# A post-norm attention and ternary FFN layer on eight cores: another front end, another order of the two batches, other engines for the subtraction, the row additions and the weights

## What was changed

- The loads that the first matmuls need (Wq, Wk and the first half of the first batch, transposed) are laid out together on the host as `lead` and come in two transfers of 384 KB. The other transfers are laid out per partition and put in another order; identity, mask, bv and b1 come in one transfer (`consts`).
- The q and k bias is loaded as one row, spread over the partitions by a matmul with ones, and copied from PSUM by ScalarE. Before, a transfer wrote it 128 times.
- GpSimd subtracts the head maximum for all eight tiles (before: five of the eight).
- The two batches go through the attention side by side, and all of the attention of batch 1 is issued on TensorE ahead of `ffn1(0)`.
- x + bo and x1 + b2 are made in place by accumulating transfers that GpSimd issues (before: 128 x 1024 additions on GpSimd). The separate buffer `res2` goes, and so does the addition of epsilon to the variance: three more numbers in the statistics stand for it.
- The ternary weights are made on ScalarE: scale by the inverse mean and add a rounding constant, then subtract it and take the sign. Before, ScalarE made the sign ahead of the mean, and VectorE compared and multiplied.
- VectorE copies the high part of the odd chunks of h in both batches (before: in batch 1 alone).

```diff
...
         QK = [(0, 1, 2, 3), (4, 5, 6, 7)]
-        G = (0, 6)
-        KV = (1, 7)
+        G = (0, 4)
+        KV = (1, 5)
         M = [(KV[b], G[b]) for b in range(NB)]
-        QT = [(2, 3), (0, 1)]
-        O = [(4, 5), (6, 7)]
-        GAMMA = (6, 2)
+        QT = [(2, 3), (6, 7)]
+        O = QT
+        GAMMA = (3, 7)
         XT = [(0, 1), (6, 7)]
         F1 = (2, 3, 4, 5)
-        F2 = [(0, 1, 5, 0), (6, 7, 1, 2)]
...
-            return f % 2 if b == 1 else 0
+            return f % 2
...
-            return int(f % 2 == 1 and f < NF - 1 or (b, f) == (0, NF - 2))
+            return int(f % 2 == 1 and f < NF - 1)
...
-                load(wqk[:, c, 0:D], wqk_src[:, c, 0:D], s_w[f"wq{c}"])
-                load(xt[0][:, c, 0:S // 2], xt_src[0][:, c, 0:S // 2], s_xt[c])
-            load(wqk[:, :, D:2 * D], wqk_src[:, :, D:2 * D], s_w["wk"])
-            load(xt[0][:, :, S // 2:S], xt_src[0][:, :, S // 2:S], s_xt_rest)
-            load(bqk_rows[:, :], bqk.to_broadcast([P, 2 * D]), s_w["bqk"])
-            load(xt[1][:, :, :], xt_src[1], s_xt_second)
-            for c in range(2):
-                load(w1[:, c, :], w1_src[:, c, :], s_w[f"w1_{c}"])
+                load(lead_sb[:, c, :], lead[:, c, :], s_lead[c])
+            load(xt_rest[:, :, :], x_rest, s_xt_rest)
+            load(xt_second[:, :, :], x_second, s_xt_second)
+            load(w1[:, 0, :], w1_t[:, 0, :], s_w["w1_0"])
             load(xs[0][:, :, :], x[0].rearrange("(p j) c -> p j c", j=NJ), s_x[0])
-            load(wv[:, :, :], wv_t.rearrange("(c p) n -> p c n", p=P), s_w["wv"])
-            load(bv_col[:, :], bv, s_w["bv"])
-            load(mask[:, :], mask_c, s_w["mask"])
-            load(ident[:, :], ident_c, s_w["ident"])
+            load(w1[:, 1, :], w1_t[:, 1, :], s_w["w1_1"])
+            load(wvo[:, :, :, :], wvo_t, s_w["wvo"])
+            for half in range(2):
+                rows = slice(half * NF // 2, (half + 1) * NF // 2)
+                load(w2[:, rows, :], w2_t[:, rows, :], s_w[f"w2_{half}"])
             load(xs[1][:, :, :], x[1].rearrange("(p j) c -> p j c", j=NJ), s_x[1])
-            for c in range(2):
-                half = slice(c * NF // 2, (c + 1) * NF // 2)
-                load(w2[:, half, :], w2_src[:, half, :], s_w[f"w2_{c}"])
-            load(wo[:, :, :], wo_t.rearrange("(c p) n -> p c n", p=P), s_w["wo"])
-            load(bo_rows[:, :], bo.to_broadcast([P, D]), s_w["bo"])
-            load(b2_rows[:, :], b2.to_broadcast([P, D]), s_w["b2"])
-            load(b1_col[:, :], b1, s_w["b1"])
...
+            def x_cols(b, j, c):
...
+            def qk_part(b, j, c):
+                if b == 1 and j == NJ - 1 and c == 0:
+                    pe.wait_ge(bias_ready, 1)
+                part = mm(ps[:, QK[b][j], :], x_cols(b, j, c), lead_sb[:, c, 0:2 * D], c == 0, c == ND - 1)
+                if c == ND - 1:
+                    part.then_inc(qk_done, 1)
...
-                for j in tiles:
+                for j in range(NJ):
+                    if c == 0:
+                        pe.wait_ge(exp_done, NJ * b + j + 1)
                     last = mm(ps[:, G[b], c * D:(c + 1) * D], xs[b][:, j, c * P:(c + 1) * P],
                               qk_exp[b][:, j, D:2 * D], j == 0, j == NJ - 1)
...
-                mm(ps[:, GAMMA[i], 0:2], ones[:, :], wsum[:, i, :], True, True).then_inc(w_total, 1)
+                pe.wait_ge(qk_added, (NJ, NB * NJ)[i])
+                for c in range(2):
+                    last = mm(ps[:, GAMMA[i], 0:1], ones[:, :], wsum[:, i, c:c + 1], c == 0, c == 1)
+                last.then_inc(w_total, 1)
...
-                    pe.wait_ge(qt_ready, NB * ND)
-                if b == 0 and j == NJ - 1:
-                    pe.wait_ge(r2_done, 1)
-                if b == 1 and j == 0:
-                    pe.wait_ge(x1lo_ready, NB * ND)
-                if b == 1 and j >= 2:
-                    pe.wait_ge(r2_done, NJ)
+                    pe.wait_ge(x1lo_ready, j + 1)
+                else:
+                    pe.wait_ge(r2_done, j + 1)
...
-            for half in (slice(0, D), slice(D, 2 * D)):
+            pe.wait_ge(s_w["bqk"], 16)
+            mm(ps[:, BIAS, :], ones[0:1, :], bqk_row[:, :], True, True).then_inc(bias_done, 1)
+            for c in range(ND):
+                pe.wait_ge(s_lead[c], 16)
+                for j in range(NJ // 2):
+                    qk_part(0, j, c)
+            pe.wait_ge(s_xt_rest, 16)
+            for j in range(NJ // 2, NJ):
                 for c in range(ND):
...
+                    qk_part(0, j, c)
+            pe.wait_ge(s_xt_second, 16)
             for j in range(NJ - 1):
                 for c in range(ND):
-                    qk_second(j, c)
-            g_half(0, 0, range(1))
+                    qk_part(1, j, c)
             k_total(0)
-            g_half(0, 0, range(1, NJ))
+            for c in range(ND):
+                qk_part(1, NJ - 1, c)
+            weight_total(0)
+            g_half(0, 0)
             g_half(0, 1)
-            for c in range(ND):
-                qk_second(NJ - 1, c, slice(0, D))
+            g_half(1, 0)
             kv_product(0)
+            k_total(1)
+            g_half(1, 1)
             q_transpose(0)
-            weight_total(0)
-            qk_second(NJ - 1, 0, slice(D, 2 * D))
             m_product(0)
-            qk_second(NJ - 1, 1, slice(D, 2 * D))
+            weight_total(1)
+            kv_product(1)
             o_product(0)
-            g_half(1, 0)
-            k_total(1)
-            weight_total(1)
-            g_half(1, 1)
+            q_transpose(1)
+            m_product(1)
+            o_product(1)
             x1_transpose(0)
-            kv_product(1)
             ffn1(0, (0, 1))
             for f in range(2, NF):
                 ffn1(0, (f,))
-                if f == 2:
-                    m_product(1)
-                if f == 4:
-                    q_transpose(1)
-                if f == 6:
-                    o_product(1)
...
-            ffn2(0, 2, range(2))
             x1_transpose(1)
-            ffn2(0, 2, range(2, NF))
+            ffn2(0, 2)
...
+            act.dma_start(bqk_row[:, :], bqk).then_inc(s_w["bqk"], 16)
+            act.dma_start(const_cols[:, :], consts).then_inc(s_w["consts"], 16)
+            act.dma_start(bo_b2_rows[:, :, :].rearrange("p a d -> p (a d)"), bo_b2.to_broadcast([P, 2 * D])).then_inc(s_w["bo_b2"], 16)
...
-            def half_of(i, c):
+            def sums(i, c):
...
-                return w[:, half, :], wq[:, half, :]
-            def signs(i, c):
-                w, wq = half_of(i, c)
                 act.wait_ge(s_w[f"w{i + 1}_{c}"], 16)
-                nc.scalar.activation(wq, w, ACT.Sign).then_inc(w_sign, 1)
-            def sums(i, c):
-                w, _ = half_of(i, c)
-                act.wait_ge(w_sign, 2 * i + c + 1)
-                nc.scalar.activation(w, w, ACT.Abs, accum_out=wsum[:, i, c:c + 1]).then_inc(w_abs, 1)
+                nc.scalar.activation(wq[:, half, :], w[:, half, :], ACT.Abs, accum_out=wsum[:, i, c:c + 1]).then_inc(w_abs, 1)
+            def w_round(i, half):
+                w = (w1, w2)[i]
+                act.wait_ge(w_inverse, i + 1)
+                act.wait_ge(w_abs, 2 * i + 2)
+                act.wait_ge(const_set, 3)
+                nc.scalar.activation(w_part(w, i, half), w_part(w, i, half), ACT.Identity, scale=w_inv[:, i:i + 1],
+                                     bias=rounder[:, 0:1]).then_inc(w_rounded, 1)
+            def w_clip(i, half):
+                w, wq = ((w1, w1q), (w2, w2q))[i]
+                act.wait_ge(w_rounded, 2 * i + half + 1)
+                nc.scalar.activation(w_part(wq, i, half), w_part(w, i, half), ACT.Sign, bias=rounder[:, 1:2]).then_inc(w_quant, 1)
...
+            act.wait_ge(bias_done, 1)
+            nc.scalar.copy(bqk_rows[:, :], ps[:, BIAS, :]).then_inc(bias_ready, 1)
             exp_tile(0, 0)
-            signs(0, 0)
             exp_tile(0, 1)
             sums(0, 0)
             exp_tile(0, 2)
-            signs(0, 1)
+            exp_tile(0, 3)
             sums(0, 1)
-            exp_tile(0, 3)
             exp_tile(1, 0)
+            exp_tile(1, 1)
             k_sum_out(0)
-            exp_tile(1, 1)
             exp_tile(1, 2)
-            signs(1, 0)
+            sums(1, 0)
+            exp_tile(1, 3)
             gt_out(0)
-            sums(1, 0)
+            sums(1, 1)
+            w_round(0, 0)
+            w_clip(0, 0)
+            k_sum_out(1)
+            gt_out(1)
             qt_out(0)
             m_out(0)
-            signs(1, 1)
-            exp_tile(1, 3)
-            sums(1, 1)
-            k_sum_out(1)
+            w_round(0, 1)
+            w_clip(0, 1)
+            w_round(1, 0)
+            w_clip(1, 0)
+            qt_out(1)
+            m_out(1)
+            w_round(1, 1)
             normalise1(0)
-            gt_out(1)
+            w_clip(1, 1)
             x1_high(0)
-            act.wait_ge(s_w["b1"], 16)
```

(181 more changed lines are left out.)

198 lines of the change are left out of this document (84 added, 114 removed).

## The program it belongs to

```python
q, k, v = proj(Wq, bq), proj(Wk, bk), proj(Wv, bv)           # x @ W.T + b, split in 16 heads
kern = lambda t: jnp.exp(t - jnp.max(t, axis=-1, keepdims=True))   # max over the 16 features of a head
q_kern, k_kern = kern(q), kern(k)
kv = jnp.einsum('bhsd,bhse->bhde', k_kern, v)
denom = jnp.einsum('bhqd,bhd->bhq', q_kern, jnp.sum(k_kern, axis=2)) + 1e-06
y = jnp.einsum('bhqd,bhde->bhqe', q_kern, kv) / denom[..., None]
x = layernorm(x + (y.transpose(0, 2, 1, 3).reshape(b, s, e) @ Wo.T + bo))
quantize = lambda W: jnp.clip(jnp.round(W / (jnp.mean(jnp.abs(W)) + 1e-05)), -1.0, 1.0)
h = jax.nn.relu(x @ quantize(W1).T + b1)
out = layernorm(x + (h @ quantize(W2).T + b2))
```

## Baseline

| | before |
|---|---|
| median of 3 runs | 92.39 us |
| lowest and highest of the 3 | 91.72 and 95.05 us |
| the profiled execution: span of its slowest core (core 5) | 93.8 us |
| spans of its eight cores | 87.4 to 93.8 us |
| busy on core 5: TensorE, VectorE, ScalarE, GpSimd | 81.9, 67.8, 44.3, 42.7 us |
| mean granted TensorE clock, core 5, core 0, core 1 | 0.838, 0.915, 0.968 |

### Profiler output for the unedited kernel

One profiled execution on the slowest core, in us unless ns is written; L12 is line 12 of the kernel. 1 busy time (PEld: TensorE's weight loads), 2 busy tenths in 40 slices (PEclk: granted clock), 3 DMA queues, 4 the chain that ended last, 5 costly groups with the idle time before them and its releaser, 6 DMA issues.

```text
span 93.8 us, 1115 instructions; the slowest of 8 cores (87.4 to 93.8 us)
## 1 busy us (share of the span) xinstructions
PE 81.9 (87%) x372; PEld 65.7 (70%) x372; DVE 67.8 (72%) x128; ACT 44.3 (47%) x76; POOL 42.7 (46%) x48
## 2 busy tenths in 40 slices
PE   5758999928999999999579999999999999999900
PEld 5625444315787778887468898889998889999800
DVE  0000299998999985869999999986568688975560
ACT  5000026992815474253408989436044989422220
POOL 1000004288319008869990551873943955044330
PEclk9999999986588888888888888888888888888888
DMA  1699999999720000000000000000000000006211
GB/s 48 97 246 163 259 335 350 242 234 279 189 52 0 0 7 0 3 0 0 0 0 0 0 0 3 7 0 0 0 3 0 0 0 0 0 7 247 86 59 56
DMA packets 5302, 6.97 MB, mean 74 GB/s; under 512 B 816, under 2 KB 4272, under 8 KB 5296
## 3 DMA queue, kind: packets, MB, share of 16 engines
q1 hardware_dynamic: 5296, 6.90, 27.6%
HBM read 5.85 MB, written 1.05 MB: 73 GB/s over the span
## 4 chain that ended last, share of the span: by engine, by line
PE 48%; DVE 16%; POOL 12%; issue 9%; DMA 8%; SPq 3%; POOLq 1%; DVEq 0%
PE ps L253 46%; DMA bqk_rows<-bqk 8%; POOL k_tok L787 5%; DVE w1q L651 4%; DVE xs L682 3%; DVE qk_max L580 3%; POOL xs L790 3%; SPq L208 3%; DVE qk_pre L575 3%; POOL qk_pre L774 2%; DVE qk_pre L584 1%; POOL rstd L813 1%; PE ps L333 1%; PE ps L302 1%; POOLq L41 1%
## 5 line engine op out<-in xcount | busy, mean ns | idle before, releaser
L253 PE MATMUL ps<-wqk,xt 128*128 128x512 f32 (+1 forms) x40 | 16.0, 541 | 1.9 <-DMA xt<-x_t 1.6
L253 PE MATMUL ps<-w2q,h_hi 128*128 128x256 f32 x64 | 17.3, 306 | 0.0
L253 PE MATMUL ps<-w2q,h_lo 128*128 128x256 f32 x64 | 17.2, 305 | 0.0
L774 POOL TENSOR_TENSOR qk_pre<-qk_pre,qk_max 128x512 f32<-128x512 f32 x5 | 5.3, 1058 | 21.4 <-DVE qk_max L580 21.4
L253 PEld LDWEIGHTS ps<-w2q,h_hi 128*128 128x128 f32 x64 | 14.1, 220 | 0.1
L253 PEld LDWEIGHTS ps<-w2q,h_lo 128*128 128x128 f32 x64 | 14.1, 220 | 0.1
L575 DVE TENSOR_TENSOR qk_pre<-ps,bqk_rows 128x512 f32<-128x512 f32 x8 | 5.5, 684 | 11.6 <-DMA bqk_rows<-bqk 11.2
L821 POOL TENSOR_TENSOR h_lo<-h_full,h_hi 128x512 fp32r<-128x512 f32 x7 | 10.2, 1454 | 8.1 <-ACT h_full L521 6.1
L253 PEld LDWEIGHTS ps<-wqk,xt 128*128 128x128 f32 x40 | 7.7, 202 | 8.7 <-issue 5.8
L253 PE MATMUL ps<-x_hi,w1q 128*128 128x512 f32 x32 | 11.5, 454 | 1.7 <-DVE thr L640 1.7
L520 ACT ACTIVATE h_hi<-ps,b_col 128x512 fp32r<-128x512 f32 x12 | 8.4, 703 | 9.3 <-PE ps L253 9.2
(11 more groups left out here) (65 smaller groups left out, 132.2 us busy)
## 6 DMA issues: line engine op xcount, KB each, us to landing
w<-w_t SPq DMA_DIRECT2D x4, 512.0 KB, 11.9
xs<-x SPq DMA_DIRECT2D x2, 512.0 KB, 12.1
xt<-x_t SPq DMA_DIRECT2D x1, 512.0 KB, 9.1
out<-res SPq DMA_DIRECT2D x1, 512.0 KB, 3.0
out<-res SPq DMA_DIRECT2D x4, 128.0 KB, 1.8
wqk<-wqk_t SPq DMA_DIRECT2D x2, 128.0 KB, 3.5
xt<-x_t SPq DMA_DIRECT2D x2, 128.0 KB, 3.7
wqk<-wqk_t SPq DMA_DIRECT2D x1, 256.0 KB, 4.9
```

Of the source, the lines that this page charges most:

```text
L253: return nc.tensor.matmul(dst, lhs, rhs, start=start, stop=stop)
L774: nc.gpsimd.tensor_tensor(heads(qk_pre[:, j, :]), heads(qk_pre[:, j, :]), qk_max[:, j, :].unsqueeze(2).to_broadcast([P, 2 * HEADS, HD]), A ...
```

## A guess before measuring

TensorE was taken to bound the kernel from the first q and k product to the last FFN product. Gains of 2.5 (head), 2.5 (gap) and 0.5 us (clock), less 1 us: 4.5 off 92.4, thus 88.0 us, range 84.3 to 91.8.

## Measured

Change in run time: +1.0%.

| | before | after |
|---|---|---|
| median | 92.39 us (17 runs, 91.72 to 95.05) | 93.56 us (17 runs, 92.81 to 95.30) |
| ratio after to before | | 1.010, 95% interval 1.006 to 1.014 |
| profiled execution: span of the slowest core | 93.8 us (core 5) | 92.1 us (core 4); time of this execution 93.93 us |
| spans of the eight cores | 87.4 to 93.8 us | 89.3 to 92.1 us |
| first matmul of the FFN, over the eight cores | 44.5 to 48.3 us | 46.1 to 47.8 us |

The kernel got 1% slower. VectorE has 11.7 us less to do, and still the end did not come earlier. The two slowest cores differ in clock: core 5 before had a mean granted clock of 0.838, core 4 after 0.951.

A forecast was written before the change was run, and what follows sets the result against it.

The forecast's parts named there:

- The head: Start of the kernel: with bias as one row and fewer transfers, VectorE starts at about 7.5 us, not 11.2; 2.5 us won.
- The gap ahead of the FFN: Core 0, 40 to 47.5 us: attention tail of batch 1 fills TensorE's 3.3 us idle, quantisation leaves VectorE; 2.5 us won.
- The clock: Ahead of the FFN: the granted clock, which fell to 0.64 after the idle stretch, stays up; 0.5 us won.
- 1 us for new waits: Deduction for new waits and matmuls, such as the bias matmul and the short wait for transposed x1: 1 us lost.
- The risk that was named: Ahead of the FFN: late accumulating transfers or GpSimd chain idle TensorE 6 us more, giving 94.5 us; slower had chance 0.08.

The follow-up runs named there:

- the order alone: Changed kernel with only the splits of h of batch 0 put ahead of the layer norm of batch 1: 98.13 us, unedited 99.29 us.

## Review

### Why the prediction was wrong

Forecast were 88.0 us, between 84.3 and 91.8, and faster with a chance of 0.78. Measured were 93.56 us against 92.39 us: slower by 1%, and outside the range.

**The main cause.** The change moved about 4.7 us of TensorE's work (on a full-clock core of the kernel before: 0.67 us for the M product, 0.79 us for the q transposes, 3.27 us for the attention product of batch 1) from between the chunks of the first FFN product to ahead of it. At full clock the front end took this in nearly for free: the FFN starts at 47.0 us on average where it started at 46.6 us. But the stretch from there to the end, which should have got 4.7 us shorter, went from 43.0 to 43.5 us. Without the moved work the first FFN product runs through in 7.7 us, the splits of h into a high and a low part are late behind the layer norm of batch 1, and TensorE waits 3.1 us for low parts; on seven of the eight cores it then runs at half its clock for a while; and then it waits 1.4 us more, because the third tile of the second product shares a PSUM bank with the transposed x1 (bank 6; the kernel before had that tile in bank 5). With the splits put ahead of the layer norm and that tile put back into bank 5 (the fourth stays in 7), and nothing else changed, the kernel took 94.7 us where the changed kernel took 99.3 us and the kernel before 97.2 us in the same rounds. At full clock the stretch from the first FFN matmul to the end then took 38.6 to 38.8 us, which is the 43.0 us of before less the 4.7 us that were moved, within 0.5 us.

**The ledger of the slowest core (core 4 after).** Stops inside the FFN: 0.58 + 0.58 + 1.89 + 1.39 = 4.4 us. Half clock: 22 matmuls from 59.95 to 64.81 us take 4.9 us, at the full-clock pace of 0.12 us they would take 2.6 us; with 0.5 us more for the transposes (1.61 us, against 1.09 us on a core at full clock) that is 2.8 us. Together 7.2 us, more than the 4.7 us of work that were moved ahead of it. Core 3, whose clock held through the same stretch, was 2.7 us quicker over it (0.3 us of that is its shorter stop). In the later rounds, where all cores were granted 0.81, the same sum for one core is 3.7 us of stops and about 1.1 us of half clock, 4.8 us; the two edits took 4.7 us off that core's stretch.

**At the lower clock the front end did not take the work in.** With 0.81 granted the FFN of the changed kernel starts at 51.0 to 51.7 us, where two cores of the kernel before at that clock started at 45.7 and 47.6 us. So the bill there is different, and it rests on two cores of another execution. It may be why the edited kernel is only 2.3% faster than the kernel before in those rounds.

**The head: 2.5 us forecast, at most 0.4 us measured.** It was argued that VectorE would start at 7.5 us once the bias rows came early. It started at 11.38 us on the slowest core, against 11.22 us (over the eight cores 10.3 to 11.4 us, before 9.7 to 13.3 us; on the average of the full-clock cores 0.4 us earlier). The bias was there in time (copied by 6.5 us); TensorE was the one that was late. Its first eight q and k matmuls took 6.46 us, the next eight 3.60 us:

```profile
5.77 6.46 PE L234 MATMUL ps<-lead_sb 128*128 128x512 f32 x8
12.07 3.60 PE L234 MATMUL ps<-lead_sb,xt_rest 128*128 128x512 f32 x8
```

and the first tile is complete only after the first halves of both leading tiles. A wait for a transfer hid a limit of TensorE close behind it, so that bringing the bias early moved VectorE's start by next to nothing. A smaller loss in the head is that ScalarE waits for w1 (its sum starts at 17.25 us) in the middle of the exponentials. With that sum behind the exponentials and the rows of bo and b2 at the end of the loads, the waits for the sum of keys went, and the gain was 0.8 to 1.5 us, by comparison with a run on another chip.

**The gap ahead of the FFN: 2.5 us forecast, about right at full clock.** On core 0 TensorE's busy time between 40 and 47.5 us went from 4.2 to 6.4 us, and its wait of 3.3 us for x1 of batch 0 is gone. This gap was read from core 0; on the slowest core before, at the lower clock, TensorE already had 5.7 us of work in the same window.

**The clock: 0.5 us forecast as won.** The fall ahead of the FFN is gone: on core 0 the granted clock between 44 and 47.5 us went from 0.64 to 1.00. But it fell in another place, at 60 us instead of 44 us, on seven of eight cores (0.50 to 0.80 between 60 and 65 us, where 1.00 is 2.4 GHz and 0.50 is 1.2 GHz). Here it fell after stops of 0.58, 0.58 and 1.89 us that followed one another with short bursts between; on the eighth core (3) the last stop was 1.55 us and it held, but on core 6 it fell after a last stop of the same length (1.56 us), so that the length of the stop alone doesn't decide it. The Trainium skill says in "TensorE: Matmul & The Clock Gate", section "What's actually happening", that the share of clock pulses let through follows how busy TensorE has just been; the trace agrees.

**1 us for new waits: the step that failed.** It counted only the wait for the transposed x1 (0.7 us measured). It priced the moved work as a gain and never asked what the engines behind the first FFN product had been doing under its cover, nor what the new bank map ties together. The stops and the half clock inside the FFN measured 7.2 us on the slowest core. The term for the head missed too, by 2 us or more, but at full clock the front end as a whole still took in 4.7 us of work and began the FFN only 0.4 us later; what made the kernel slower lies in the new waits.

**Slips in the figures.** 92.4 less 4.5 us is 87.9 us, not 88.0; and 6 us on top of that forecast is 94.0 us, not the 94.5 us given for the way to a slower kernel. And of the four pieces of quantisation that VectorE lost, the two of w1 took 2.3 us each, those of w2 1.8 us. None of this changes the outcome.

**The risk that was named was the wrong one.** The accumulating transfers or the single engine that subtracts were held to be the likeliest way to a slower kernel. With all four transfers left out the changed kernel took 99.3 us where the kernel before took 97.1 us, 2.2 us more, as the unedited one did beside it in other rounds (2.1 us), so they are not it. Waits for the sum of keys of up to 2.0 us did come, but they went when ScalarE's sum was moved, with GpSimd still subtracting for all eight tiles, so they can't be charged to GpSimd.

Not settled: no run put the moved work back between the chunks of the first FFN product, so that its cover is argued from the rows before (waits for h_lo of 0.3 us) and after. The change also gave VectorE four copies of about 0.4 us each in the same stretch, which ScalarE made before; no run takes them away alone, but the edited kernel keeps them and recovers the time all the same. Why the order alone gives so little time is told by the cores of the rounds at the lower clock: TensorE still waits 1.8 us for x1, on three cores the clock falls to 0.50 after that, and the slowest core, which sets the time, is one of them.

### What to carry to other kernels

Work that is taken out from between the steps of a pipeline was time for the engines behind it: before counting it as won, take the rate at which they deliver from the rows and lay it against the undiluted rate of the step ahead. Then order each engine's list by who needs what first, as a layer norm that is wanted 10 us later has no place ahead of a split that is wanted now, and check every reused PSUM bank for a wait that the new order brings. Where one of eight cores sets the time, look at the stretch in question on every core: with the third tile's bank alone changed the stretch from the first FFN matmul to the end got 1.6 us shorter on the median core, and the time only 0.35 us (93.27 us against 93.62 us), and a stop that is left can still bring half the clock on the core that counts.

### What the runs showed of the hardware

- TensorE is slow at first although the records grant it 1.00: on core 4 the one-row bias matmul took 1.14 us for each of its two passes, and the weight loads of the q and k matmuls came 0.86 us apart on core 1 until 8.4 us and 0.43 us apart from 9.1 us on. In these rows the pace of the matmuls shows the slow start, and the granted clock doesn't.
- A subtraction of two 128x512 tiles in SBUF takes VectorE 0.68 us alone and up to 1.79 us beside one on GpSimd, which itself goes from 1.27 to 1.98 us. The Trainium skill, "SBUF — State Buffer", section "🔬 SBUF: two separate sides", states that a VectorE instruction with two SBUF inputs and a GpSimd instruction that reads SBUF hold the shared port pair in turn, each for its whole length; the durations agree: 0.68 + 1.27 us is 1.95 us, where the longest are 1.79 and 1.98 us. A split handed to GpSimd can therefore free less of VectorE than its 0.68 us.
- The accumulating transfer of 512 KB takes GpSimd 1.3 us to issue and lands after 5.5 us. Leaving out all four made no difference that could be seen in the time.
- The same kernel before took 97.1 us in one group of rounds and 92.4 us in the next on the same chip; in the slower one many cores had a mean granted clock near 0.83. The lower level, 0.81, can hold for some cores of a die alone: in the first profile cores 4 and 5 had it and cores 6 and 7 of the same die did not.
